# A four-stage image kernel: quarter outputs in one bank, a two-step corner sum and a new order of all calls

## What was changed

From image 1 on the output projection of stage 0, its division and its transposes go by quarters of two tiles through the single bank c1 instead of by halves through the pair pa; both halves of the first convolution and of the offsets of stage 1 use the bank d0 instead of the pair pd; image 0's stage 2 makes its scores in pa alone instead of pa and pc in turn. The corner sum, one reduction over four strided corners, becomes two additions: two corners onto two, then one onto one, with a drain between. The small setup product of stage 3 is made earlier, in c1, and the group norm's variance becomes a call of its own. The order of all calls on TensorE, ScalarE and VectorE is new; two stretches of it are shown, the rest is left out.

```diff
--- before.py
+++ after.py
...
-        def p0_pair(b, h):
-            return pa if b else (pd, pq)[h]
-
-        def tr0_bank(b, h):
-            return a0 if b else (c0, c1)[h]
-
-        def s2_pair(t):
-            return (pa, pc)[t % 2]
+
+        def out_tiles(b, i):
+            return range(2 * i, 2 * i + 2) if b else range(4 * i, 4 * i + 4)
+
+        def outs_before(b):
+            return 4 * b - 2 if b else 0
+
+        def outs_done(b, h):
+            return outs_before(b) + (h + 1) * (2 if b else 1)
+
+        def p0_bank(b, i):
+            return c1 if b else (pd, pq)[i][:, :]
+
+        def tr0_bank(b, i):
+            return c1[:, 0:2 * P] if b else (c0, c1)[i]
+
+
+        def conv1_bank(b, h):
+            return d0 if b else (d0, d1)[h]
+
+
+        def s2_pair(b, t):
+            return (pa, pc)[t % 2] if b else pa
...
-            def l0_out(b, h):
-
-                pe.wait_ge(o4_copied, 2 * b + h + 1)
-                if b and b + 1 < BATCH and h == 0:
-                    pe.wait_ge(shift0_done, 2 * b + 4)
+            def l0_out(b, i):
+
+                tiles = out_tiles(b, i)
+                pe.wait_ge(o4_copied, 2 * b + tiles[0] // 4 + 1)
                 if b:
-                    pe.wait_ge(x1_ready, 2 * b + h)
-                for t in range(4):
-                    last = nc.tensor.matmul(p0_pair(b, h)[:, 2 * t * P:2 * t * P + P + 1],
-                                            o4[:, h * HALF + t * P:h * HALF + (t + 1) * P], wt("wp0"), start=True, stop=True)
+                    pe.wait_ge(x1_ready, outs_before(b) + i)
+                    pe.wait_ge(v0_ready, min(b + 2, BATCH))
+                    pe.wait_ge(tab_copied, 3 * b)
+                for n, t in enumerate(tiles):
+                    last = nc.tensor.matmul(p0_bank(b, i)[:, 2 * n * P:2 * n * P + P + 1], o4[:, tile(t)], wt("wp0"),
+                                            start=True, stop=True)
                 last.then_inc(p0_mm, 1)
 
-            def l0_turn(b, h):
-                pe.wait_ge(n0_done, 2 * b + h + 1)
-                for t in range(4):
-                    last = nc.tensor.transpose(tr0_bank(b, h)[:, tile(t)], on4[:, 4 * h + t, :], ident)
+            def l0_turn(b, i):
+                pe.wait_ge(n0_done, outs_before(b) + i + 1)
+                for n, t in enumerate(out_tiles(b, i)):
+                    last = nc.tensor.transpose(tr0_bank(b, i)[:, tile(n)], on4[:, t, :], ident)
                 last.then_inc(tr0_mm, 1)
 
 
             def l1_conv1(b, h):
-                pe.wait_ge(x1_ready, 2 * b + h + 1)
+                pe.wait_ge(x1_ready, outs_done(b, h))
                 if b == 0 and h == 0:
                     pe.wait_ge(weights_in, 16)
                 if b and h == 0:
                     pe.wait_ge(off_read, b)
-                if h and b in FIRST_SAMPLES:
-                    pe.wait_ge(st_copied, FIRST_SAMPLES[b][-1] + 1)
-                nc.tensor.matmul(pd[:, half(h)], wt("w1"), xall[:, b, half(h)], start=True, stop=True).then_inc(conv1_mm, 1)
+                if b and h:
+                    pe.wait_ge(cells_done, 2 * CORNERS * b + CORNERS)
+                nc.tensor.matmul(conv1_bank(b, h), wt("w1"), xall[:, b, half(h)], start=True, stop=True).then_inc(conv1_mm, 1)
...
+                if b == 0 and t:
+                    pe.wait_ge(max2_done, t)
+                if b and t == 1:
                     pe.wait_ge(v2_ready, b + 1)
-                if t >= 2:
+                if b and t >= 2:
                     pe.wait_ge(max2_done, TILES * b + t - 1)
-                scores(t, 0, s2_pair(t), s2_mm)
+                scores(t, 0, s2_pair(b, t), s2_mm)
...
+            l0_shifted(3, 1, 6)
+            l0_shifted(3, 1, 7)
+            l0_turn(3, 0)
+            l1_conv2(0)
             l0_values(3, 1, 0)
-            l0_shifted(3, 1, 5)
-            l0_shifted(3, 1, 6)
-            l1_table(2, 0)
-            l0_shifted(3, 1, 7)
-            l1_table(2, 1)
-            l1_table(2, 2)
-            l0_values(3, 1, 1)
-            l0_values(3, 1, 2)
-            l1_turn(0, 3)
-            l0_turn(3, 0)
-            l0_values(3, 1, 3)
             l0_out(3, 1)
-            l1_conv1(3, 0)
-            l0_turn(3, 1)
-            l3_weights()
-            l1_conv1(3, 1)
-            l1_offsets(3, 0)
-            l1_offsets(3, 1)
-            l1_turn(0, 4)
-            l1_table(3, 0)
-            l1_turn(0, 5)
-            l1_turn(0, 6)
-            l1_offsets_turn(3)
-            l1_table(3, 1)
-            l1_turn(0, 7)
-            l1_conv2(0)
             l1_conv3(0)
-            l1_turn(1, 0)
+            for n in range(1, 4):
+                l0_values(3, 1, n)
             l2_qk(0, 0)
             l2_qk(0, 1)
+            l0_turn(3, 1)
+            l0_out(3, 2)
+            l0_turn(3, 2)
+            l1_conv1(3, 0)
+            l2_scores(0, 0)
+            l0_out(3, 3)
+            l0_turn(3, 3)
+            l2_scores(0, 1)
+            l1_turn(1, 0)
+            l1_conv1(3, 1)
+            l2_scores(0, 2)
+            l2_scores(0, 3)
+            l1_table(3, 0)
+            l1_table(3, 1)
+            l2_shift(0, 0)
+            l2_scores(0, 4)
...
-            def l0_norm(b, h):
-                dve.wait_ge(p0_mm, 2 * b + h + 1)
-                four = p0_pair(b, h)[:, :].rearrange("p (t c) -> p t c", c=2 * P)
-                own = inv0[:, 4 * h:4 * h + 4].rearrange("p (t a) -> p t a", a=1)
-                nc.vector.reciprocal(own, four[:, :, P:P + 1])
-                dve.drain()
-                nc.vector.tensor_tensor(on4[:, 4 * h:4 * h + 4, :], four[:, :, 0:P], own.to_broadcast([P, 4, P]), ALU.mult)\
+            def l0_norm(b, i):
+                dve.wait_ge(p0_mm, outs_before(b) + i + 1)
+                tiles = out_tiles(b, i)
+                own = slice(tiles[0], tiles[-1] + 1)
+                bank = p0_bank(b, i).rearrange("p (t c) -> p t c", c=2 * P)
+                inverse = inv0[:, own].rearrange("p (t a) -> p t a", a=1)
+                nc.vector.reciprocal(inverse, bank[:, :, P:P + 1])
+                dve.drain()
+                nc.vector.tensor_tensor(on4[:, own, :], bank[:, :, 0:P], inverse.to_broadcast([P, len(tiles), P]), ALU.mult)\
                     .then_inc(n0_done, 1)
 
-            def l0_add(b, h):
-                dve.wait_ge(tr0_mm, 2 * b + h + 1)
-                nc.vector.tensor_tensor(xall[:, b, half(h)], tr0_bank(b, h), xall[:, b, half(h)], ALU.add).then_inc(x1_ready, 1)
+            def l0_add(b, i):
+                dve.wait_ge(tr0_mm, outs_before(b) + i + 1)
+                tiles = out_tiles(b, i)
+                own = xall[:, b, tiles[0] * P:(tiles[-1] + 1) * P]
+                nc.vector.tensor_tensor(own, tr0_bank(b, i), own, ALU.add).then_inc(x1_ready, 1)
...
             def l1_add(b, t):
                 if TILES * b + t >= 2:
                     dve.wait_ge(st_mm, TILES * b + t - 1)
-                nc.vector.tensor_reduce(samples[:, t % 2, :].rearrange("p (k r) -> p k r", r=R),
-                                        weighed[:, :, :].rearrange("p k (c r) -> p k r c", r=R),
-                                        axis=X, op=ALU.add).then_inc(sample_ready, 1)
+                nc.vector.tensor_tensor(weighed[:, :, 0:2 * R], weighed[:, :, 0:2 * R], weighed[:, :, 2 * R:4 * R], ALU.add)
+                dve.drain()
+                nc.vector.tensor_tensor(samples[:, t % 2, :].rearrange("p (k r) -> p k r", r=R), weighed[:, :, 0:R],
+                                        weighed[:, :, R:2 * R], ALU.add).then_inc(sample_ready, 1)
                 dve.drain()
...
-            def l3_norm(b):
+            def l3_variance(b):
                 dve.wait_ge(g_mm, b + 1)
                 nc.vector.tensor_copy(gmom[:, :], b1[:, 0:2])
                 dve.drain()
                 nc.vector.tensor_scalar(gsq[:, :], gmom[:, 0:1], gmom[:, 0:1], EPS, ALU.mult, ALU.subtract)
                 dve.drain()
                 nc.vector.tensor_tensor(gvar[:, :], gmom[:, 1:2], gsq[:, :], ALU.subtract).then_inc(gvar_ready, 1)
+
+            def l3_norm(b):
...
             l0_qk(1, 0)
             l0_qk(1, 1)
+            l0_max(1, 0)
             l0_norm(0, 0)
+            l0_max(1, 1)
+            l0_add(0, 0)
+            l0_max(1, 2)
+            l0_max(1, 3)
+            shift_parts(0, shift0_ready)
             l0_norm(0, 1)
-            l0_add(0, 0)
             l0_add(0, 1)
-            for n in range(6):
+            for n in range(4, 8):
                 l0_max(1, n)
-            shift_parts(0, shift0_ready)
-            l0_max(1, 6)
+            shift_parts(1, shift0_ready)
             l1_rows(0)
-            l0_max(1, 7)
-            shift_parts(1, shift0_ready)
+            l3_weights()
             l0_qk(2, 0)
             l0_qk(2, 1)
-            for n in range(5):
+            for n in range(4):
                 l0_max(2, n)
             shift_parts(0, shift0_ready)
+            l0_max(2, 4)
+            l0_norm(1, 0)
+            l0_add(1, 0)
```

(356 more changed lines are left out.)

730 lines of the change are left out of this document (335 added, 395 removed).

## What the kernel has to compute

```python
# stage 0: attention, R = 32
attn = softmax((Wq x)^T (Wk x) / sqrt(32));  x = Wp (attn (Wv x)) + x
# stage 1: deformable bottleneck
h = relu(bn1(w1 x))                     # 128 -> 32 channels
off = conv3x3(h, woff) + boff           # 9 taps: y, x, mask
samp = bilinear(h, y, x) * sigmoid(m)   # 4 corners of a cell, weighed and summed, per tap
x = relu(bn3(w3 relu(bn2(w2 samp + b2))) + x)
# stage 2: attention, 16 channels for q and k
x = gamma * (softmax((wq x)^T (wk x)) (wv x)) + x
# stage 3: group norm, attention with 128 channels
h = group_norm(x)
w = softmax((Wq h)^T (Wk h) / sqrt(128));  x = (x + Wp (w (Wv h))) / sqrt(2)
```

## The kernel as it stood

| what | value |
|---|---|
| median of three runs | 839.25 us (837.68 to 849.73) |
| the profiled execution | 835.23 us, its span 833.3 us |
| TensorE matmuls | 543.6 us busy, 65% of the span |
| TensorE weight loads | 356.2 us, 43% |
| VectorE | 343.8 us, 41% |
| ScalarE | 289.3 us, 35% |
| GpSimd, 288 gathers | 280.6 us, 34% |
| chain that ended last | TensorE 45%, "another core or an unknown queue" 24%, issue 10%, VectorE 9%, ScalarE 8% |
| mean granted TensorE clock | 0.773 of full speed |

### Its profile

The page is one execution under the profiler, slowest core; times in us unless marked ns, Lnnn a source line. Parts: engine busy times, 40 slices in busy tenths (PEclk is TensorE's granted clock), DMA queues, the critical chain, the costliest instruction groups (busy, mean ns, idle before and its releaser), DMA issues.

```text
span 833.3 us, 7248 instructions
## 1 busy us (share of the span) xinstructions
PE 543.6 (65%) x2688; PEld 356.2 (43%) x2688; DVE 343.8 (41%) x508; ACT 289.3 (35%) x485; POOL 280.6 (34%) x292
## 2 busy tenths in 40 slices
PE   5975330067923768421829672993788897999797
PEld 3433120023412324210815451672466674777575
DVE  6353100056410368421426440670544776644431
ACT  3643100026510553201304331450245552676154
POOL 0005777400276427775342675057150000000000
PEclk9986555579975875655858885786689998999899
DMA  3001111100111002111010211011010000000000
GB/s 150 1 26 41 51 54 54 31 0 1 44 54 45 29 10 72 54 54 38 23 35 13 72 48 38 26 33 54 7 42 9 26 2 1 1 1 26 1 1 25
DMA packets 12562, 26.92 MB, mean 32 GB/s; under 512 B 4976, under 2 KB 5616, under 8 KB 12528
## 3 DMA queue, kind: packets, MB, share of 16 engines
q0 software_dynamic: 9216, 18.89, 8.0%
q1 hardware_dynamic: 2880, 6.52, 2.1%
q10 hardware_dynamic: 432, 1.05, 0.3%
HBM read 21.99 MB, written 4.46 MB: 32 GB/s over the span
## 4 chain that ended last, share of the span: by engine, by line
PE 45%; another core or an unknown queue 24%; issue 10%; DVE 9%; ACT 8%; DVEq 2%; DMA 1%; ACTq 0%
PE pd L579 7%; PE pq L571 4%; PE pq L346 4%; PE pc L371 4%; DVE neg_max L1555 3%; PE pa L317 3%; PE pa L516 2%; PE pa L561 2%; PE pc L561 2%; PE pc L516 2%; PE pa L545 2%; PE pd L516 1%; PE pd L440 1%; PE pc L541 1%
## 5 line engine op out<-in xcount | busy, mean ns | idle before, releaser
L285 POOL DMA_INDIRECT got<-cell_table,rows_all x288 | 280.4, 974 | 345.8 <-DMA cell_table<-tabS 131.2
L346 PE MATMUL pq<-q_stack,k_stack 128*128 128x512 f32 x120 | 62.4, 563 | 93.5 <-issue 69.1
L1555 DVE TENSOR_REDUCE neg_max<-pa 128x1 f32<-128x1024 f32 x44 | 53.7, 1221 | 124.3 <-remote 95.3
L1089 ACT ACTIVATE expT<-pq 128x512 f32<-128x512 f32 x64 | 36.3, 596 | 135.0 <-remote 79.2
L317 PE MATMUL pa<-k_stack,q_stack 96*128 96x512 f32 x88 | 39.8, 541 | 65.1 <-DVE neg_max L1555 59.0
L346 PEld LDWEIGHTS pq<-q_stack,k_stack 128*128 128x128 f32 x120 | 26.6, 230 | 126.2 <-issue 85.3
L579 PE MATMUL pd<-v3T,probsT 128*128 128x128 f32 x512 | 70.8, 296 | 14.5 <-issue 6.2
L579 PEld LDWEIGHTS pd<-v3T,probsT 128*128 128x128 f32 x512 | 67.5, 210 | 21.7 <-ACT probsT L1062 12.6
L1639 DVE TENSOR_REDUCE samples<-weighed 128x288 f32<-128x1152 f32 x32 | 69.1, 2161 | 4.1 <-PE pd L440 2.2
L317 PEld LDWEIGHTS pa<-k_stack,q_stack 96*128 96x128 f32 x88 | 18.3, 242 | 83.0 <-DVE neg_max L1555 71.7
L1173 ACT ACTIVATE expT<-pq 128x512 f32<-128x512 f32 x56 | 31.7, 597 | 47.4 <-remote 28.0
(11 more groups left out here) (175 smaller groups left out, 807.8 us busy)
## 6 DMA issues: line engine op xcount, KB each, us to landing
got<-cell_table,rows_all POOLq DMA_INDIRECT x288
cell_table<-tabS SPq DMA_DIRECT2D x4, 512.0 KB
out_dram<-cells SPq DMA_DIRECT2D x8, 256.0 KB, 2.0
xall<-x_dram SPq DMA_DIRECT2D x2, 512.0 KB, 8.5
wts<-weights_dram SPq DMA_DIRECT2D x1, 778.5 KB, 6.0
xall<-x_dram ACTq DMA_DIRECT2D x2, 256.0 KB, 5.2
xall<-x_dram ACTq DMA_DIRECT2D x1, 512.0 KB, 8.4
cell_table<-tabS SPq DMA_DIRECT2D x4, 64.0 KB
```

Of the source, the lines that this page charges most:

```text
L285: nc.gpsimd.indirect_dma_start(got[:, t, k, :], None, tables[b % 2], bass.IndirectOffsetOnAxis(ap=rows_all[:, b, at:at + 1], axis=0)).then ...
L346: nc.tensor.matmul(bank, k_stack[stack][:, tile(j)], q_stack[stack][:, half(h)], start=True, stop=True)\
L1555: nc.vector.tensor_reduce(neg_max[:, t:t + 1], pair[:, :], axis=X, op=ALU.max, negate=True)\
```

## A guess before measuring

Bounds: gather standstills in the first half, a pipeline of the last two attentions in the second. 839 - 10 (corner sum) - 25 (order) + 10 (serial steps) = 814 us, 8 times in 10 between 770 and 855.

## On the chip

Faster: a run takes 4.0% less time than it did.

The changed kernel took 819.73 us in the median of ten runs (799.78 to 827.26), the kernel before 839.6 us on the same chip (832.15 to 852.37). The ratio 0.9598 (95% interval 0.9498 to 0.9697) leaves out runs more than 1.5% above the fastest of the same kernel, which are eight of twelve of the changed kernel, two more than the ten above; the plain medians give 0.976, so the gain is best read as 2 to 5%. The profiled execution has a span of 809.8 us against 833.3 us before, 23.5 us less.

A forecast was written before the change was run, and what follows sets the result against it.

The forecast's parts named there:

- The corner sum: VectorE's 32 tile sums: about 0.95 us less each, 30 us in all, of which a third, 10 us, reaches the end.
- The order: The new order and freed bank fill 25 us of the 82 us that images 1 and 2 pay.
- the 82 us: Second half: what images 1 and 2 together pay above the 87 us that one image's work costs.
- added serial steps: Four outputs instead of two for images 1 to 3, one score pair for image 0: together 10 us more.
- The means that the forecast named: Image 0's second attention starts ahead of image 3's first convolution; later convolutions leave one bank free.
- The standstills: First half, while GpSimd gathers: VectorE waits 60.42 us, until 168.76 us; a new order does not remove it.
- The way to the slower side: Image 2's or 3's gather falls on an undisturbed stretch: another stop of half the 60 us, giving 870 us.

## Review

### Why the prediction was right in its total and wrong in its place

**The main cause.** The changed kernel is faster because its new order with the freed banks and its cheaper corner sum each save time, and the saving does not need the gathers. With eight of nine gathers left out in both kernels the unexplained waits all but vanish from the chain, and the changed kernel is still 23.1 us faster (588.34 to 565.22 us). With all gathers the new order and banks alone took 0.9874 of the time before (0.9812 to 0.9936), and the two additions alone 0.9818 (0.9757 to 0.9879); the whole change took 0.9598 (0.9498 to 0.9697).

Two things stay open. With all gathers the traces do not show the saving as shorter work: outside the unexplained waits the chain has 547 us before and 546 us after, and these waits fell from 287 to 264 us, so how the saving turns into shorter waits is not shown. And TensorE's 2,688 matmuls themselves take less time with the new order. Without the gathers they were busy for 498.6 us at a mean granted clock of 0.897 in the kernel before, for 499.1 us at 0.903 with the two additions alone, for 487.3 us at 0.921 with the order and banks alone and for 489.4 us at 0.912 with both. So with the order's 16 us go some 10 us less of matmul time, at a higher clock; whether the clock rose because of the order, and how much of the gain it made, was not tried.

**The total.** 814 us was forecast, and 0.9598 of the 839 us is 806 us; the median was 819.73 us. The forecast's range, 770 to 855 us, and its direction held. That the sum came out so near is partly luck: one term was too small and another came true in a place for which it was not forecast.

**The corner sum: its cost was right, its weight on the path was a guess.** The forecast took about 0.95 us off each of 32 sums, 30 us in all. The trace has 757 + 458 ns instead of 2161 ns: 0.95 us, 30.2 us. It let a third reach the end, 10 us, because VectorE was mostly idle. The two additions alone saved 15 us (10 to 20), about half of it, and an estimated 7 us with eight of nine gathers left out. No share of busy time would have given these: in the kernel before without those gathers VectorE was busy for 49.8 of the 60 us from 190 to 250 us, the two additions brought that to 42.0 us, and image 0 reached stage 3 no earlier (264 instead of 262 us), while the new order with the old sum brought it there at 247 us. Why a reduction is dear here can be read from the rows: it takes 1.88 ns for each of the 1152 elements that it reads with a step of 32 values, while a reduction over 1024 values side by side, the maximum of the scores, takes 1221 ns, 1.19 ns for each. The additions, over values side by side, take (757 - 458) / 288 = 1.04 ns for each result more. The Trainium skill, in "SBUF — State Buffer", section "Door 1: The DMA port swizzle", says that SBUF has lines of 16 bytes and that each access which crosses to a new line pays a penalty; these rates agree with it, though no run here varied the step alone.

**The order: near in size, wrong in place.** The forecast let the new order fill 25 us of the 82 us that images 1 and 2 pay above the last images' 87 us, in the half behind the first stage 3, and took 10 us off again for added serial steps. The order and banks alone saved about 10 us with the gathers (1.3% of 824 us) and an estimated 16 us without eight of nine of them, near the 15 us net. But the trace shows it in the other half: stage 3 of image 0 begins at 411.70 us instead of 439.88 us, and the periods behind it went from 154.1, 102.4 and 86.9 us to 152.3, 107.5 and 87.5 us. That step failed: of the 82 us nothing was filled, the same excess is now 85 us, so the nearness of the size is luck.

The means that the forecast named, image 0's second attention (stage 2) ahead of image 3's first convolution, acts as forecast only without the gathers: its first product moves from 216.36 to 190.17 us, image 3's last outputs and convolution go between its products, and its stage 3 begins 15.6 us earlier. With all gathers its first product came later, at 338.24 us instead of 329.70 us. What shrank there is the stage itself, from 110 to 73.5 us: 36 instead of 65 gathers were issued in it, and the unexplained waits on its chain fell from 66 to 20 us, while those ahead of it grew by 21 us. The 10 us of the serial steps were not measured by themselves.

**The standstills: a new order does not remove them.** That held for the one that the forecast had read, VectorE's wait of 60 us: the standstill ends at 168 us in both kernels, some 11 us after image 0's last gather. Under image 0's stage 2 the new order did make the waits shorter, as the 20 us instead of 66 show. Gathers and standstills together cost 27.9% of the time before in the kernel before and 26.8% of it in the changed kernel (the full ratio less that with one gather in nine). The difference, some 10 us, is as large as its uncertainty, so a part of the gain from the gathers is neither shown nor ruled out. The 82 us are the gathers' price for images 1 and 2: with one gather in nine the kernel before has periods of 93.3, 91.6 and 88.2 us, an excess of 8.5 us.

**The way to the slower side.** The forecast priced a gather falling on an undisturbed stretch at 30 us more, and added them to the old 839 us; on top of its own 814 us they give 844 us, inside its range. The changed kernel did not go that way. The nearest run is the kernel before with image 2's gathers held until image 0 had passed stage 2. Stage 3 of image 0 then began at 380 us instead of 440 us, and stage 3 of image 1 at 602 us instead of 594 us; the 60 us came back as waits of 62.63 us on ScalarE and 69.76 us on VectorE, and the whole took 1.0244 of the time (1.0056 to 1.0433), 20 us more (5 to 36). So the standstill was moved and not removed, and the price of 30 us is neither confirmed nor excluded.

### What to carry to other kernels

An engine's busy share, over the span or in one stretch, says little about what its time is worth: here 8 us less of VectorE's time, in a stretch where it was busy for 49.8 of 60 us, brought the next stage no earlier. Put the cheaper instruction into the old kernel alone and time it. When long waits cover a trace, cut their cause out of both kernels and compare what is left; 23 us could be told from noise at 570 us, and no single run at 820 us, with a spread of 27 us, would have shown its parts. Then look whether the saving stands at the same place in the full kernel; here it did not. A wait that disappears from one stage is a gain only if it does not come back in the next one.

### What the runs showed of the hardware

TensorE's results were seen late while the gathers ran, though GpSimd's data did not fall behind: VectorE stood idle for 1.5 us in all ahead of the 32 weighings that read the gathered cells. In the kernel before, the first row is a score product, whose record ends at 126.13 us; the second is TensorE's next one, which waited for VectorE's maximum over the first:

```profile
124.93 1.20 PE L317 MATMUL pa<-k_stack,q_stack 96*128 96x512 f32 x2
...
170.04 1.22 PE L317 MATMUL pa<-k_stack,q_stack 96*128 96x512 f32 x2 [43.91 <-DVE neg_max L1555]
```

VectorE began that maximum at 168.76 us, 42.6 us after the record's end, and ended it at 169.98 us; TensorE's wait for VectorE ended 0.06 us behind it. The Trainium skill, in "Perfetto Trace Analysis", section "Summary: the profiler window per engine type", says that the end in a TensorE record is an estimate; this row is in keeping with that, but does not tell a product that ended late from a notice of it that came late. With one gather in nine such waits make less than 3 us of the chain in either kernel. Whether the number of gathers, their rate, their bytes or the way in which GpSimd issues them holds TensorE or its notices up was not tried, and the cause stays open.
